# Linear attention plus mixture of experts: outputs kept feature-major, denominators from running sums of keys, their products shared by VectorE and GpSimd

## The chip, the cores and the metric

The kernel runs on the 8 cores of one Trainium2 chip, each with its own share of the tokens and no exchange between them. The metric is the device time of the slowest core, in microseconds (us). Engines are named as the profile does: PE is TensorE, DVE is VectorE, ACT is ScalarE, POOL is GpSimd, SP issues the transfers.

## The reference

x is (4, 1024, 128). A layer norm is followed by two branches whose results are added to x. All is float32.

```python
xn = layernorm(x)
q, k, v = heads(xn @ wq.T), heads(xn @ wk.T), heads(xn @ wv.T)      # 16 heads of 64
phi(t) = exp(t @ omega.T - 0.5 * sum(t * t)) / 8                    # 64 features
kv_cumsum = cumsum(phi(k) outer v, over tokens)
k_cumsum = cumsum(phi(k), over tokens)
out = phi(q) @ kv_cumsum
z = 1 / (sum(phi(q) * k_cumsum) + 1e-6)
attn = (out * z) @ wo.T + bo
# ffn: the two best of 8 experts for each token, softmax over the two logits
ffn = sum over experts of comb * ((silu(xn @ W1) * (xn @ W3)) @ W2)     # hidden 192
x + attn + ffn
```

## The kernel before, in words

**Split.** A core takes half of one sequence: 4 tiles of 128 tokens of its own (`OWN`), and the 4 tiles ahead of them (`FIRST_OWN`), which it reduces to the state that its own tokens start from. Eight steps (`STEPS`) go over the tiles. In each, PE makes raw keys and exponents of two halves (512 columns each), ACT squares and exponentiates, DVE sums squares (`norms`, L815) and subtracts half of them (`exponents`, L825). From step 4 on there are also values, raw queries (for their norms, `norms_q`, L839), transposes of the key features (`turn`, L1183) which DVE copies to `k_t` (`take_turn`, L834), and per tile the running state of all heads (`add_to_state`, L1170; ACT copies it to `state`, L637). DVE splits the query norms into a high and a low part (L846, L847), PE turns them, and `project_q` (L1116 to L1121) makes the exponents of the queries of a pair of heads; ACT makes `q_t` of them (L576).

**Products in parts.** Most float32 products run as three products of high and low parts (`three`, L1041 to L1043, 512 columns each). So the weights are split: POOL does this for w1, w3, wo and w2 (`split`: a copy L456, then a subtraction L458), from gate_done on, one after the other.

**The loop over the 8 pairs of heads.** For a pair PE makes `scores` (L1274: keys against queries, two heads in two row halves of the array), DVE multiplies by the causal mask (L944), PE makes `outputs` (L1285: queries against `state`; L1292: masked scores against `v_own`) token-major, with a column of ones per head that gives the denominator; DVE adds an epsilon, inverts and multiplies (`normalise`, L952, L953, L960); PE turns the result back (`turn_att`, L1308); ACT and DVE split it (L726, L970) and PE adds the output projection to bank Y. Beside this run the 12 blocks of the expert network: `up` (two threefold products), ACT's silu (L654), DVE's `hidden` (L978), POOL's weighting `hid_w` (L547), ACT's `hid_upper` (L733), DVE's `hid_lower` (L985), PE's `down`. `up(n)` has one pair of banks, H and G, and so waits for `hidden(n - 1)`.

**What sets the order.** The order on each engine is written out by hand; each engine runs its list in order and waits on semaphores. PSUM banks of the first part are handed out by a ring over the list `order` (banks 2 to 7); who takes a bank waits for whoever read it last.

## Time and profile before

| what | us |
|---|---|
| median of 3 runs | 152.79 (151.18 to 152.89) |
| the profiled execution, its own time | 152.67 |
| span of its slowest core (core 5), from first to last instruction | 150.8 |
| spans of the 8 cores | 147.9 to 150.8 |
| busy in that span: PE, DVE, ACT, POOL | 139.5, 91.1, 70.8, 60.1 |

The span is shorter than the time by what lies around it, 1.9 us. Busy times overlap. All times within the span are counted from the first instruction of the core.

### The profile page before, as it was taken

What the parts mean: (1) busy time and instruction counts of PE and PEld (TensorE: products, weight loads), DVE (VectorE), ACT (ScalarE), POOL (GpSimd) and SP (SyncE); (2) the same over time, 40 slices, a digit from 0 to 9 for tenths busy, and PEclk for the clock granted to TensorE, in tenths of its full rate; (3) what the DMA queues carried; (4) which work ended last, traced back from release to release, by engine and by line L of the source; (5) the groups of instructions that cost most, each with busy time, mean ns of one, the idle gap of its engine ahead of it and who ended that gap; (6) DMA issues with size and microseconds to landing.
All of it is one profiled execution on the core that took longest, in us unless ns stands there. A gap on an engine that the chain in (4) does not pass through costs nothing.

```text
span 150.8 us, 2555 instructions; the slowest of 8 cores (147.9 to 150.8 us)
## 1 busy us (share of the span) xinstructions
PE 139.5 (92%) x954; PEld 113.9 (76%) x954; DVE 91.1 (60%) x181; ACT 70.8 (47%) x132; POOL 60.1 (40%) x63
## 2 busy tenths in 40 slices
PE   6698899999999799997994999999999999999992
PEld 6576676477678688886873788879888797979881
DVE  1456989986585497785004457555484654757453
ACT  3044774786493987885635312124143231432110
POOL 6100389999910049999301220333222333213000
PEclk9999999999999999999999599999999999999999
DMA  4699991000000000013676840000000000000002
GB/s 96 176 211 328 322 289 52 2 0 0 2 0 4 0 2 4 4 20 55 131 179 125 185 126 23 0 0 0 0 4 0 0 2 0 4 0 2 0 0 70
DMA packets 9500, 9.13 MB, mean 61 GB/s; under 512 B 1136, under 2 KB 7952, under 8 KB 9488
## 3 DMA queue, kind: packets, MB, share of 16 engines
q1 hardware_dynamic: 9488, 8.97, 23.3%
q8 instruction: 7, 0.11, 0.3%
q14 instruction: 5, 0.04, 0.1%
HBM read 8.69 MB, written 0.28 MB: 59 GB/s over the span
## 4 chain that ended last, share of the span: by engine, by line
PE 72%; ACT 4%; DVE 3%; issue 1%; DVEq 0%; ACTq 0%
PE psum L1041 13%; PE psum L1043 12%; PE psum L1042 12%; PE psum L1292 9%; PE psum L1274 5%; PE psum L1285 5%; PE psum L1135 2%; PE psum L1308 2%; PE psum L1170 2%; PE psum L1183 2%; ACT state L637 1%; DVE xn L790 1%; PE psum L1121 1%; PE psum L1116 1%; PE psum L1118 1%; PE psum L1117 1%
## 5 line engine op out<-in xcount | busy, mean ns | idle before, releaser
L547 POOL TENSOR_TENSOR hid_w<-hid,expert_w 128x512 f32<-128x512 f32 x12 | 15.5, 1296 | 49.1 <-DVE hid L978 45.2
L978 DVE TENSOR_TENSOR hid<-psum,silu 128x512 f32<-128x512 f32 x12 | 8.3, 691 | 19.5 <-ACT silu L654 19.5
L733 ACT ACTIVATE hid_high<-hid_w 128x512 fp32r<-128x512 f32 x12 | 7.6, 632 | 23.8 <-POOL hid_w L547 23.8
L1292 PE MATMUL psum<-v_own,masked 128*128 128x65 f32 x128 | 15.2, 272 | 0.0
L1292 PEld LDWEIGHTS psum<-v_own,masked 128*128 128x128 f32 x128 | 14.9, 192 | 0.0
L654 ACT ACTIVATE silu<-psum 128x512 f32<-128x512 f32 x12 | 7.2, 597 | 16.4 <-PE psum L1043 16.4
L944 DVE TENSOR_TENSOR masked<-psum,causal 128x1024 f32<-128x1024 f32 x8 | 9.8, 1223 | 5.7 <-PE psum L1274 5.7
L1041 PE MATMUL psum<-x_high,w_high 128*128 128x512 f32 x24 | 10.3, 428 | 2.2 <-DVE hid L978 2.2
L825 DVE SCALAR_TENSOR_TENSOR arg<-half_norm,psum 128x512 f32<-128x512 f32 x16 | 10.9, 684 | 1.1
L609 ACT ACTIVATE phi<-arg 128x512 f32<-128x512 f32 x16 | 9.9, 626 | 3.2 <-DVE arg L825 3.2
L815 DVE TENSOR_REDUCE half_norm<-sq 128x8 f32<-128x512 f32 x16 | 10.8, 677 | 0.4 <-ACT sq L599 0.4
L599 ACT ACTIVATE sq<-psum 128x512 f32<-128x512 f32 x16 | 9.6, 597 | 2.6 <-PE psum L1043 2.0
L1274 PEld LDWEIGHTS psum<-q_t,k_t 64*128 64x128 f32 x128 | 8.4, 201 | 3.1 <-issue 2.8
L458 POOL TENSOR_TENSOR w_low<-w_raw,w_high 128x1536 fp32r<-128x1536 f32 x3 | 10.5, 3505 | 0.2
L515 POOL TENSOR_TENSOR phi_sum<-phi_sum,phi 128x512 f32<-128x512 f32 x8 | 10.2, 1292 | 0.4 <-ACT phi L609 0.4
L1274 PE MATMUL psum<-q_t,k_t 64*128 64x128 f32 x128 | 9.9, 298 | 0.0
L1043 PE MATMUL psum<-x_low,w_high 128*128 128x512 f32 x24 | 9.9, 412 | 0.0
L1042 PE MATMUL psum<-x_high,w_low 128*128 128x512 f32 x24 | 9.8, 407 | 0.0
L456 POOL CAST w_high<-w_raw 128x1536 fp32r<-128x1536 f32 x3 | 4.4, 1476 | 12.8 <-issue 12.8
L1285 PE MATMUL psum<-state,q_t 128*128 128x130 f32 x64 | 8.6, 277 | 0.0
L985 DVE TENSOR_TENSOR hid_low<-hid_w,hid_high 128x512 fp32r<-128x512 f32 x12 | 8.2, 682 | 0.4 <-ACT hid_high L733 0.4
L1041 PE MATMUL psum<-wk_high,x_high 128*128 128x512 f32 x16 | 7.5, 471 | 0.6 <-DVE wk_low L803 0.5
(164 smaller groups left out, 332.8 us busy)
## 6 DMA issues: line engine op xcount, KB each, us to landing
w_raw<-w SPq DMA_DIRECT2D x3, 768.0 KB, 10.2
expert_w<-gate_rows SPq DMA_DIRECT2D x8, 256.0 KB, 9.1
expert_w<-gate_rows SPq DMA_DIRECT2D x8, 128.0 KB, 9.3
wk_rows<-wk SPq DMA_DIRECT2D x2, 256.0 KB, 4.9
wq_rows<-wq SPq DMA_DIRECT2D x1, 512.0 KB, 7.8
wq_raw<-wq_t SPq DMA_DIRECT2D x2, 256.0 KB, 9.3
wv_full<-wv_t SPq DMA_DIRECT2D x2, 256.0 KB, 9.7
wo_raw<-wo_t SPq DMA_DIRECT2D x1, 448.0 KB, 12.7
```

The costliest lines, as they stand in the source:

```text
L458: nc.gpsimd.tensor_tensor(low_part[:, at], raw_part[:, at], high_part[:, at].bitcast(F32), ALU.subtract).then_inc(ready, 1)
L515: nc.gpsimd.tensor_tensor(phi_sum[:, at], phi_sum[:, at], phi[:, step % 2, at], ALU.add).then_inc(phi_summed, 1)
L547: nc.gpsimd.tensor_tensor(hid_w[:, n % 2, :], hid[:, n % 2, :], expert_w[:, n, :], ALU.mult).then_inc(weighted, 1)
L609: nc.scalar.activation(phi[:, step % 2, half * HALF:(half + 1) * HALF], arg[:, u % 2, :], ACT.Exp).then_inc(phi_ready, 1)
L815: nc.vector.tensor_reduce(half_norm[:, u % 2, :], sq[:, u % 2, :].rearrange("p (h d) -> p h d", d=HEAD), AX.X, ALU.add).then_inc(norm_read ...
L825: nc.vector.scalar_tensor_tensor(arg[:, u % 2, :].rearrange("p (h d) -> p h d", d=HEAD), half_norm[:, u % 2, :].unsqueeze(2).broadcast_to( ...
L1041: mm(dst, w_high, r_high, start=begin, stop=False, skip_group_check=not (begin and end))
L1042: mm(dst, w_low, r_high, start=False, stop=False, skip_group_check=not (begin and end))
L1043: return mm(dst, w_high, r_low, start=False, stop=end, skip_group_check=not (begin and end))
L1274: last = mm(psum[:, SCORES.start + h, at], k_t[of_head, pair, at], q_t[of_head, pair, at], start=True, stop=True)
L1285: mm(part, q_t[:, pair, t * P:(t + 1) * P], state[:, t, pair * PAIR_VAL:(pair + 1) * PAIR_VAL], start=(t % 2 == 0), stop=False, skip_group ...
L1292: last = mm(part[:, h * VAL:(h + 1) * VAL], masked[:, pair % 2, h, t, :], v, start=False, stop=True, skip_group_check=True)
```

## The change

Outputs are made feature-major (features on partitions, tokens in columns), so `turn_att` and the ones column go, and ACT and DVE read the output banks directly. The denominators come from elsewhere, for all heads at once ahead of the loop: DVE scans `k_t` along the tokens into `k_sums` (16 scans of 256 columns: `sum_keys(0, pair)` in steps 6 and 7, `sum_keys(1, pair)` behind the last `take_turn`), `k_sums` is multiplied by `q_t` (even pairs on DVE, `times_query`; odd pairs on POOL, ahead of all `hid_w`), PE sums over the features of each head (`sum_queries`), turns the sums, DVE inverts and splits them (`invert`), PE turns them back, and per pair PE spreads them over the features (`spread`) and DVE scales the queries by them (`scale_query`). The state has one bank and one copy; its denominators come by `prefix_z`. POOL makes a second table of heads, `head_rows`, behind the splits. The blocks of the experts are dealt out anew (`UPS`, `DOWNS`), five ups and three downs ahead of the loop.

```diff
+        SUM_BEHIND = {6: range(0, PAIRS // 2), 7: range(PAIRS // 2, PAIRS)}
-        BESIDE = 2
-        blocks_beside = [[n for n in range(BESIDE * pair, BESIDE * (pair + 1)) if n < BLOCKS] for pair in range(PAIRS)]
+        UPS = [[6], [7], [8], [9], [10], [11], [], []]
+        DOWNS = [[3, 4], [5, 6], [7], [8], [9], [10], [11], []]
...
@@ gpsimd, behind the split of w2
+            pool.wait_ge(q_raw_psum, HALVES * OWN)
+            nc.gpsimd.tensor_copy(head_rows[:, :].rearrange("p (h d) -> p h d", d=HEAD),
+                                  marks[:, :].unsqueeze(2).broadcast_to([P, HEADS, HEAD])).then_inc(heads_marked, 1)
+
+            for pair in range(1, PAIRS, 2):
+                pool.wait_ge(summed_to[1], pair + 1)
+                pool.wait_ge(q_ready, pair + 1)
+                nc.gpsimd.tensor_tensor(k_sums[:, pair, :], k_sums[:, pair, :], q_t[:, pair, :], ALU.mult).then_inc(q_sums_ready[1], 1)
...
@@ scalar
+            gate_unit(0)
+            gate_unit(1)
+            hid_upper(0)
+            gate_unit(2)
+            hid_upper(1)
+            gate_unit(3)
+            act.wait_ge(rec_turned, 1)
+            nc.scalar.activation(per_head_t[0:2 * HEADS, :], psum[0:2 * HEADS, REC_TURNED, :], ACT.Copy).then_inc(rec_ready, 1)
+            gate_unit(4)
+            hid_upper(2)
+            gate_unit(5)
...
@@ vector
+            def sum_keys(part, pair):
+
+                first_col, cols = part * SPAN // 2, slice(part * SPAN // 2, (part + 1) * SPAN // 2)
...
+                nc.vector.tensor_tensor_scan(out=k_sums[:, pair, cols], data0=one[:, 0:1].broadcast_to([P, SPAN // 2]),
+                                             data1=k_t[:, pair, cols], initial=initial, op0=ALU.mult,
+                                             op1=ALU.add).then_inc(summed_to[part], 1)
...
+            def scale_query(pair):
+
+                dve.wait_ge(rec_psum, pair + 1)
+                dve.wait_ge(q_sums_ready[pair % 2], pair // 2 + 1)
+                nc.vector.tensor_tensor(q_t[:, pair, :], psum[:, REC, :], q_t[:, pair, :], ALU.mult).then_inc(q_scaled, 1)
...
+            for pair in range(PAIRS):
+                sum_keys(1, pair)
+                if pair % 2 == 0:
+                    times_query(pair)
+                if pair >= PAIRS - 2:
+                    hidden(pair - PAIRS + 2)
+            hidden(2)
+            copy_den()
+            hid_lower(0)
+            invert()
+            hidden(3)
+            hid_lower(1)
+            scale_query(0)
+            hidden(4)
+            hid_lower(2)
+            mask(0)
+            scale_query(1)
+            hidden(5)
+            for pair in range(PAIRS - 1):
+                mask(pair + 1)
+                if pair + 2 < PAIRS:
+                    scale_query(pair + 2)
+                for n in DOWNS[pair]:
+                    hid_lower(n)
+                att_lower(pair)
+                for n in UPS[pair]:
+                    hidden(n)
...
@@ tensor
+            def sum_queries():
+
+                from_ring([DEN])
+                pe.wait_ge(consts, DEN_CONSTS)
+                for pair in range(PAIRS):
+                    pe.wait_ge(q_sums_ready[pair % 2], pair // 2 + 1)
+                    first_col = 2 * (PAIRS - 1 - pair)
+                    for t in range(OWN):
+                        last = mm(psum[t * GROUP:(t + 1) * GROUP, DEN, 0:P], to_head[:, first_col:first_col + GROUP],
+                                  k_sums[:, pair, t * P:(t + 1) * P], start=(pair == 0), stop=(pair == PAIRS - 1),
+                                  skip_group_check=True)
...
+                def read_state(t, bank, start):
+                    tok = slice(t * P, (t + 1) * P)
+                    for h in range(2):
+                        rows = slice(h * HEAD, (h + 1) * HEAD)
+                        mm(psum[rows, bank, tok], state[rows, t, pair * HEAD:(pair + 1) * HEAD], q_t[rows, pair, tok],
+                           start=start, stop=False, skip_group_check=True)
+
+                def add_values(t, bank):
+                    tok = slice(t * P, (t + 1) * P)
+                    for h in range(2):
+                        rows = slice(h * HEAD, (h + 1) * HEAD)
+                        last = mm(psum[rows, bank, tok], v_own[:, t, (2 * pair + h) * HEAD:(2 * pair + h + 1) * HEAD],
+                                  masked[:, pair % 2, h, t, :], start=False, stop=True, skip_group_check=True)
...
+            up(1)
+            up(2)
+            sum_queries()
+            up(3)
+            turn_den()
+            down(0)
+            up(4)
+            turn_rec()
+            down(1)
+            spread(0)
+            down(2)
             scores(0)
-            for pair in range(PAIRS):
...
+            spread(1)
+            up(5)
+            for pair in range(PAIRS - 1):
+                scores(pair + 1)
+                if pair + 2 < PAIRS:
+                    spread(pair + 2)
+                outputs(pair)
+                for n in UPS[pair][:1]:
+                    up(n)
+                for n in DOWNS[pair]:
+                    down(n)
                 if pair >= 1:
...
+                    output_projection(pair - 1)
+                for n in UPS[pair][1:]:
+                    up(n)
+            output_projection(PAIRS - 2)
+            outputs(PAIRS - 1)
```

The order on DVE in steps 6 and 7, before: the raw query norms (`q_norm`), the key norms (`half_norm`), the exponents (`arg`), the split of the query norms and the copies of the turned keys.

```order
L834 COPY k_t<-psum 128x4x128 x2
L839 TENSOR_REDUCE q_norm<-sq_q 128x8
L815 TENSOR_REDUCE half_norm<-sq 128x8
L825 SCALAR_TENSOR_TENSOR arg<-half_norm,psum 128x512
L846 CAST q_norm_parts<-q_norm 128x4x16
L847 TENSOR_TENSOR q_norm_parts<-q_norm,q_norm_parts 128x4x16
L815 TENSOR_REDUCE half_norm<-sq 128x8
L825 SCALAR_TENSOR_TENSOR arg<-half_norm,psum 128x512
L834 COPY k_t<-psum 128x4x128 x4
```

The same place of DVE now. The scans are listed as SCALAR_TENSOR_TENSOR on `k_sums`; their inputs in memory are `one` and `k_t`.

```order
L852 COPY k_t<-psum 128x4x128 x2
L883 SCALAR_TENSOR_TENSOR k_sums<-one,z_prefix,k_t 128x256 x4
L857 TENSOR_REDUCE per_head<-sq_q 128x8
L833 TENSOR_REDUCE half_norm<-sq 128x8
L843 SCALAR_TENSOR_TENSOR arg<-half_norm,psum 128x512
L864 CAST per_head_parts<-per_head 128x4x16
L865 TENSOR_TENSOR per_head_parts<-per_head,per_head_parts 128x4x16
L833 TENSOR_REDUCE half_norm<-sq 128x8
L843 SCALAR_TENSOR_TENSOR arg<-half_norm,psum 128x512
L852 COPY k_t<-psum 128x4x128 x2
L883 SCALAR_TENSOR_TENSOR k_sums<-one,z_prefix,k_t 128x256 x4
L852 COPY k_t<-psum 128x4x128 x2
```

Four scans stand ahead of the last query norm and four ahead of the last copy of turned keys.

On POOL, from the splits to the end, before:

```order
L458 TENSOR_TENSOR w3_low<-w3_raw,w3_high 128x1536
L456 CAST wo_high<-wo_raw 128x896
L458 TENSOR_TENSOR wo_low<-wo_raw,wo_high 128x896
L456 CAST w2_high<-w2_raw 128x1536
L458 TENSOR_TENSOR w2_low<-w2_raw,w2_high 128x1536
L547 TENSOR_TENSOR hid_w<-hid,expert_w 128x512 x12
```

and now:

```order
L477 TENSOR_TENSOR w3_low<-w3_raw,w3_high 128x1536
L475 CAST wo_high<-wo_raw 128x896
L477 TENSOR_TENSOR wo_low<-wo_raw,wo_high 128x896
L475 CAST w2_high<-w2_raw 128x1536
L477 TENSOR_TENSOR w2_low<-w2_raw,w2_high 128x1536
L559 CAST head_rows<-marks 128x1024
L565 TENSOR_TENSOR k_sums<-k_sums,q_t 128x512 x4
L574 TENSOR_TENSOR hid_w<-hid,expert_w 128x512 x12
```

The splits stay; one copy and four products come between them and the first `hid_w`.

## Rows read from the trace of the kernel before

**Rows 1.** The page: slowest core, and busy time of each engine.
```profile
span 150.8 us, 2555 instructions; the slowest of 8 cores (147.9 to 150.8 us)
...
PE 139.5 (92%) x954; PEld 113.9 (76%) x954; DVE 91.1 (60%) x181; ACT 70.8 (47%) x132; POOL 60.1 (40%) x63
```

**Rows 2.** Timeline of PE behind the first scores: start, us, instruction, idle before, releaser.
```profile
82.15 0.50 PE L1041 MATMUL psum<-x_high,w_high 128*128 128x512 f32 x1 [2.23 <-DVE hid L978]
```

**Rows 3.** The chain that ended last, one pair of the loop: start, us, what.
```profile
99.23 1.09 PE psum L1274 x16
...
101.68 0.23 PE psum L1043
101.91 0.44 PE psum L1308 x4
102.35 0.90 PE psum L1285 x8
103.24 1.73 PE psum L1292 x16
...
108.44 1.09 PE psum L1274 x16
```

**Rows 4.** Groups of instructions by line and shape: busy us, mean ns of one.
```profile
L547 POOL TENSOR_TENSOR hid_w<-hid,expert_w 128x512 f32<-128x512 f32 x12 | 15.5, 1296 | 49.1 <-DVE hid L978 45.2 <-issue 3.9
...
L944 DVE TENSOR_TENSOR masked<-psum,causal 128x1024 f32<-128x1024 f32 x8 | 9.8, 1223 | 5.7 <-PE psum L1274 5.7
...
L985 DVE TENSOR_TENSOR hid_low<-hid_w,hid_high 128x512 fp32r<-128x512 f32 x12 | 8.2, 682 | 0.4 <-ACT hid_high L733 0.4
...
L733 ACT ACTIVATE hid_high<-hid_w 128x512 fp32r<-128x512 f32 x12 | 7.6, 632 | 23.8 <-POOL hid_w L547 23.8
...
L1170 PE MATMUL psum<-v_own,phi 128*64 128x65 f32 x96 | 3.5, 224 | 0.9 <-ACT state L637 0.9
...
L1022 DVE TENSOR_TENSOR x_y<-psum,x_in_s 128x256 f32<-128x256 f32 x2 | 0.8, 420 | 0.2 <-PE psum L1373 0.2
```

**Rows 5.** Timeline of DVE in step 7: start, us, instruction.
```profile
62.34 0.69 DVE L839 TENSOR_REDUCE q_norm<-sq_q 128x8 f32<-128x512 f32 x1 [0.48 <-ACT sq_q L566]
...
64.41 0.49 DVE L846 CAST q_norm_parts<-q_norm 128x64 fp32r<-128x64 f32 x1
64.94 0.88 DVE L847 TENSOR_TENSOR q_norm_parts<-q_norm,q_norm_parts 128x64 fp32r<-128x64 f32 x1
...
66.50 0.69 DVE L825 SCALAR_TENSOR_TENSOR arg<-half_norm,psum 128x512 f32<-128x512 f32 x1
```

**Rows 6.** Timeline of POOL beside it.
```profile
61.34 3.51 POOL L458 TENSOR_TENSOR w_low<-w_raw,w_high 128x1536 fp32r<-128x1536 f32 x1
64.79 0.94 POOL L456 CAST wo_high<-wo_raw 128x896 fp32r<-128x896 f32 x1
65.81 2.10 POOL L458 TENSOR_TENSOR wo_low<-wo_raw,wo_high 128x896 fp32r<-128x896 f32 x1
67.84 1.48 POOL L456 CAST w_high<-w_raw 128x1536 fp32r<-128x1536 f32 x1
69.40 3.50 POOL L458 TENSOR_TENSOR w_low<-w_raw,w_high 128x1536 fp32r<-128x1536 f32 x1
```

**Rows 7.** DVE's normalising of x: ns of one (least, median, most), and a stretch.
```profile
L790 DVE TENSOR_SCALAR xn<-x_in_s,mv,rstd x8: 341/883/1303, 5.5 to 28.7; 128x128 f32<-128x128 f32 x8
...
22.56 2.29 DVE L790 TENSOR_SCALAR xn<-x_in_s,mv,rstd 128x128 f32<-128x128 f32 x2
```

**Rows 8.** Timeline of POOL in that stretch.
```profile
22.24 3.76 POOL L515 TENSOR_TENSOR phi_sum<-phi_sum,phi 128x512 f32<-128x512 f32 x3
```

**Rows 9.** Busy time by stretch: PE, PEld, DVE, ACT, POOL, granted PE clock, DMA share, GB/s.
```profile
82.15:84.15 2.00, 2.00 (x6) 1.51 (x6) 1.08 (x1) 0.59 (x1) 1.29 (x1) 0.61 0.92 132
84.15:86.40 2.25, 2.25 (x19) 1.63 (x17) 1.01 (x2) 0.64 (x2) 0.17 (x1) 0.59 0.84 216
```

**Rows 10.** The last instruction of the chain.
```profile
148.20 0.42 DVE x_out L1027
```

More of the change, by code:

```diff
@@ L296, in linear_attention_plus_moe @@
                     order.append(("fold", HALVES + half))
+                if step == PREFIX_STATE_STEP and half == 0:
+                    order.append(("z", 0))
             if step == GATE_STEP:
@@ L526, in _ @@
             sum_features(3)
-            for t in range(OWN):
-                constant(nc.gpsimd.memset(state[:, t, :], 0.0))
             pool.wait_ge(folded, 1)
@@ L935, in _ @@
                     gate_weights()
+                for pair in SUM_BEHIND.get(step, ()):
+                    sum_keys(0, pair)
             for half in range(HALVES):
@@ L1275, in scores @@
                 last.then_inc(score_psum, 1)
+            def sum_queries():
+                from_ring([DEN])
+                pe.wait_ge(consts, DEN_CONSTS)
+                for pair in range(PAIRS):
+                    pe.wait_ge(q_sums_ready[pair % 2], pair // 2 + 1)
[4 more added lines that the diff above has]
+                                  skip_group_check=True)
+                last.then_inc(den_psum, 1)
@@ new lines, in turn_den, with turn_rec @@
+            def turn_den():
+                from_ring([DEN_TURNED])
+                pe.wait_ge(den_copied, 1)
+                nc.tensor.transpose(psum[:, DEN_TURNED, 0:P], den[:, :], ident[:, :]).then_inc(den_turned, 1)
+            def turn_rec():
+                pe.wait_ge(rec_split, 1)
+                for t in range(OWN):
+                    last = nc.tensor.transpose(psum[0:2 * HEADS, REC_TURNED, t * P:(t + 1) * P], per_head_parts[:, t, :].bitcast(F32),
+                                               ident[:, :])
+                last.then_inc(rec_turned, 1)
@@ L1277, in outputs, with spread @@
+            def spread(pair):
+                if pair == 0:
+                    from_ring([REC])
+                    pe.wait_ge(heads_marked, 1)
+                    pe.wait_ge(rec_ready, 1)
+                else:
+                    pe.wait_ge(q_scaled, pair)
+                mm(psum[:, REC, :], head_rows[:, pair * P:(pair + 1) * P], per_head_t[:, :], start=True,
+                   stop=True).then_inc(rec_psum, 1)
             def outputs(pair):
+                bank = OUT[pair % 2]
                 if pair == 0:
-                    from_ring(range(OUT.start, OUT.stop))
-                else:
-                    pe.wait_ge(att_ready, pair)
@@ new lines, in add_values @@
+                def add_values(t, bank):
+                    tok = slice(t * P, (t + 1) * P)
+                    for h in range(2):
+                        rows = slice(h * HEAD, (h + 1) * HEAD)
+                        last = mm(psum[rows, bank, tok], v_own[:, t, (2 * pair + h) * HEAD:(2 * pair + h + 1) * HEAD],
+                                  masked[:, pair % 2, h, t, :], start=False, stop=True, skip_group_check=True)
+                    return last
+                if pair < PAIRS - 1:
+                    for t in range(OWN):
+                        read_state(t, bank, t == 0)
+                    pe.wait_ge(masked_ready, pair + 1)
+                    for t in range(OWN):
+                        last = add_values(t, bank)
+                    last.then_inc(out_psum, 1)
@@ L1299, in turn_att @@
                 else:
                     pe.wait_ge(att_low_ready, pair)
-                pe.wait_ge(att_ready, pair + 1)
-                for t in range(OWN):
-                    if pair == PAIRS - 1 and t == OWN // 2:
-                        last.then_inc(att_turned, 1)
-                        pe.wait_ge(att_ready, pair + 2)
-                    bank = LAST_ATT[t // (OWN // 2)] if pair == PAIRS - 1 else ATT
-                    last = nc.tensor.transpose(psum[:, bank, t * P:(t + 1) * P], att[:, pair % 2, t, :], ident[:, :])
@@ L1309, in turn_att @@
-                last.then_inc(att_turned, 1)
+                    for t in range(OWN):
+                        read_state(t, LAST_OUT[t // (OWN // 2)], t % (OWN // 2) == 0)
+                    pe.wait_ge(masked_ready, pair + 1)
+                    for i in range(2):
+                        for t in range(i * OWN // 2, (i + 1) * OWN // 2):
+                            last = add_values(t, LAST_OUT[i])
+                        last.then_inc(out_psum, 1)
             def output_projection(pair):
```

320 lines of the change are left out of this document (138 added, 182 removed).

## The prediction

> **What bounds the kernel now.** I read the page first: PE is busy for 139.5 of 150.8 us, DVE for 91.1, ACT 70.8, POOL 60.1 [rows 1]. The waits come next. Behind the queries PE waits once for another engine, 2.23 us for the first `hid`, from 79.92 to 82.15, with the first scores (1.2) ahead of it and the queries' products ending at 78.7 [rows 2]; the chain that ended last is then PE alone. One pair of the loop takes 108.44 - 99.23 = 9.2 us of it: scores 1.09, transposes 0.44, products with the state 0.90, with the values 1.73, and 21 products of 512 columns at 0.23 [rows 3]. So what leaves PE's list counts in full there, and what is put on DVE, ACT or POOL counts only where PE comes to wait for it. The timelines of DVE and POOL, read side by side, show the third thing, on which my forecast rests: the two get in each other's way.
>
> **Where DVE waits without a semaphore.** DVE's L847, a subtraction of 64 columns with both inputs in memory, took 0.88 us, from 64.94 to 65.82 [rows 5]. POOL's copy of wo ended at 65.73 [rows 6]. The cast ahead of it took 0.49 and ended at 64.90; POOL's subtraction for w3 ended at 64.85 [rows 5, 6]. A DVE instruction of the same kind and ten times the columns takes 0.68 [rows 4], so neither time is work. `xn`, 128 columns from memory, takes 341 ns at best and 1303 at worst, and two of them took 2.29 us beside three POOL instructions of 3.76/3 = 1.25 [rows 7, 8]: each waited for one whole POOL instruction, and POOL's next went in between. Exponents and norms, which have one input in memory or none, keep their 0.69 beside a busy POOL [rows 5].
>
> The Trainium skill (SBUF — State Buffer, "Who interferes with whom") states this as an exclusive lock for a whole instruction: VectorE with two inputs in SBUF against a GpSimd instruction that reads SBUF. The trace agrees for the subtraction (0.88 us). For the scan no row shows it; by the rule of the Trainium skill it falls under the lock, since `one` and `k_t` both lie in SBUF, and the sum is the one below. Without the lock the sum is that of my second rival.
>
> **Length of a scan.** No row shows one. DVE's 256 columns with one input in memory take 0.42 us, 512 with two take 0.68 [rows 4]. Those are my ends. A sum carried from column to column is unlikely to run faster than plain columns; I take the longer, and 0.6 from start to start (DVE's follow each other 0.08 sooner than their length). The other end takes off 0.25 each.
>
> The Trainium skill (DVE: opcode table, instruction layouts, handler registers and perf-mode slots, "Datapath and trigger behaviour") says that the built-in scan runs at half throughput. As an estimate from it, 256 columns cost what 512 plain ones do, 0.68 us; at full throughput the sum would be about 2 us less.
>
> **Part 1, up to step 6: nothing.** The state copy shrinks from four instructions to one, most of a wait of 0.9 (L1170 in [rows 4]); `prefix_z` adds 8 products with full weights, some 0.8 of PE. I set the two against each other, at 0, give or take 0.7.
>
> **Part 2, steps 6 and 7: +9.3 us.** DVE comes to its four first scans at 61.9. POOL is in w3's subtraction until 64.85 [rows 6]. Then they alternate as in rows 7 and 8, one scan for one POOL instruction: scan to 65.45, wo copy to 66.35, scan to 66.95, wo subtraction to 69.05, scan to 69.65, w2 copy to 71.1, scan to 71.7, and w2's subtraction runs to 75.2. Norms and exponents (62.34 to 64.41 before, 2.07) bring DVE to 73.8; the cast waits until 75.2; the subtraction behind it waits for the new `head_rows` copy (1024 columns, 1.0 by the rate of the w copies) until 76.2. The last norms and exponents end at 77.6 (1.4 behind that end, as from 65.82 to 67.19 before [rows 5]), the exponential 0.62 later, PE's transposes at 79.2. The queries' products begin there instead of at 69.9. Meanwhile PE stands still: it needs a bank that the exponents of unit 14 free, at 73.8, then the query norms at 76.2. These are stalls of about 6 and 2 us at a place where it had none over 1 us.
>
> **Part 3, the denominators ahead of the loop.** DVE copies turned keys to 78.8, scans four (no POOL work then) to 81.2, copies again to 82.4. Then seven scans and four products, 11 x 0.6 = 6.6, with POOL's products of pairs 1, 3 and 5 in between, 3 x 1.25: 92.75. `hidden(0)`, which released PE at 82.15 [rows 2], stands there, though its silu is ready at 91 (9.3 later than before). Scan 7 ends at 94.0, POOL's product of pair 7 at 95.3. Only then comes `hid_w(0)`, to 96.6. From there the chain goes through engines one at a time, each 0.6 to 0.7 for 512 columns [rows 4]: `hid_high(0)` and silu 2 on ACT, 97.8; `hidden(2)` 98.5; `up(3)`, six products at 0.23, 99.9; `turn_den` 100.4; four small steps of `invert` 101.3; `hidden(3)` 101.95; `up(4)` 103.4; `turn_rec` 103.9; copy on ACT 104.6; silu 4, `hid_high(2)` 105.9; `hid_low(2)` 106.95; `down(2)` 107.7; scores 108.9; mask (1.22 [rows 4]) 110.1; `scale_query(1)` 110.8. There the loop begins. `sum_queries` (64 instructions; by L1170, 3.5/96 = 0.036 each for 65 columns, they take 2.0 to 2.3; one after the other at 128 columns 6.8) lies in a wait; the higher end adds 3.
>
> **Part 4, the loop: 46.3 us.** Per pair: scores 1.18 with their entry, `spread` 0.23 + 0.1 for the change of tile, state and values 1.0 each, the blocks of the experts. The two 1.0 are the uncertain ones: 16 instructions each. Scores, which also run in two halves of the array at 128 columns, take 1.09 [rows 3]. The column halves of L1170 take 0.036 for 65 columns, less than the 0.054 of one after the other; at 128 columns twice the work gives about 1.0. Ends: 0.85 and 1.7. With one `up`, one `down` and one projection (12 products, 2.8) a pair takes 6.35. The seven turns hold 12, 15, four times 12, and 6 products (without `spread`): 6.35 + 7.05 + 25.4 + 4.65 = 43.45. Projection 6 and the last outputs add 0.7 + 2.1. DVE has some 3.7 us of work in a turn, ACT 1.9, POOL 1.3; they stay hidden. As before `up` waits for the preceding `hidden`, now a turn old.
>
> **Part 5, the end: 3.9.** The sum in bank Y closes ahead of the last outputs. Behind them: copy to `att_last`, its product, the addition, 1.7; from the end of `x_out` (148.62 [rows 10]) to the end of the span 2.2.
>
> **Part 6, the clock.** Behind the 2.2 us wait PE was granted 0.61 and 0.59 of 2.4 GHz over 2.0 and 2.25 us, so 1.2 GHz for most of it [rows 9]. That cost 1.7 us. The changed kernel has such waits at `up(2)`, `up(3)` and `down(2)`, and a longer one in step 7; what is slowed behind that one is hidden by DVE's chain. I add 1.7 once; the ends are 0 and 4.
>
> **Sum.** 110.8 + 46.3 + 3.9 + 1.7 = 162.7, against 150.8. The profiled time was 152.67, 1.9 above its span and 0.1 from the median 152.79, so 164.6.
>
> **The rivals.** All times are with the same 1.9.
>
> First, DVE keeps its turn over all four scans: it then waits for w3's subtraction only, then for single POOL instructions at the cast and behind. Following that through, step 7 ends about 4.4 and `hidden(0)` 3.5 sooner: 161. For it: the scans need no new semaphore between them. Against it: the two `xn` needed none either, and waited twice.
>
> Second, scans don't collide with POOL at all. Then the first four cost 2.4 less slack, 1 us at the queries; the chain of part 3 is fed by silu 0 at 82.4 and ends at 100.9; 100.9 + 46.3 + 3.9 + 1.7 = 152.8, so 154.7, no change that a measurement tells (2% is about what it can, 149.7 to 155.8). For it: no row has a scan. Against it: L847, the cast and `xn`.
>
> Third, the other side: no collision, scans at 0.42, state and values at 0.85 each and no fall of the clock. From 152.8: 1.2, 2.4 and 1.7 off, 147.5, so 149.4, faster. The place is part 3: with no wait at all the end is 78.7 + 13.0 (PE's own work ahead of the loop) + 46.3 + 3.9 = 141.9, so the 0.8 us saved per pair wins once waits and clock ahead of the loop cost under 8.9. For it: the loop is purely PE's and clearly shorter. Against it: `up(3)` needs POOL's first `hid_w` through ACT's list whatever the scans do.
>
> Worse is possible too: value products one after the other (+5), sums at 6.8 (+3), clock at 4 (+2): 170 and over.
>
> **How the numbers follow.** The forecast gets 0.62, DVE keeping its turn 0.12, no collision 0.17, the fast side 0.09. Slower by over 2% is 0.62 + 0.12 and a little of the third case's upper end, 0.75; within 2% 0.16; faster 0.09. The forecast's own range is 160 to 169. No collision begins at 153, and the fast side lies below; with the low end at 154 some 0.15 is left out there, and 170 leaves little above.
>
> **What would show it.** Scans of step 6 with recorded lengths up to 3 us that end where a POOL instruction ends; PE waiting some 6 us for `arg` at about 68; queries begun near 79; `hid_w(0)` near 95; the loop's turn at 6.3 to 6.4. Scans of one length beside w3's subtraction would make the main step wrong, a turn over 7 part 4.

## The result, and the profile after

The changed kernel takes 167.42 us (median; 165.65 to 174.1), against 152.69 for the kernel before beside it: a ratio of 1.095, with a 95% interval from 1.083 to 1.107. It is slower, by 14.7 us. In some executions, that of 174.1 us among them, the cores of one die show a lower granted clock; ratios and intervals leave such slow ones out, medians do not. The profiled execution took 167.27 us, with a span of 165.5 on its slowest core.

The page of the changed kernel has these lines where [rows 1] stand for before; the last two are 40 slices of PE's busy share and of its granted clock, in tenths:

```profile
span 165.5 us, 2764 instructions; the slowest of 8 cores (161.3 to 165.5 us)
...
PE 144.7 (87%) x1047; PEld 111.0 (67%) x1047; DVE 112.0 (68%) x190; ACT 67.3 (41%) x121; POOL 63.1 (38%) x68
...
PE   6797999999999999604999496689999999999993
...
PEclk9999999999978999965699959968999999999999
```

PE is busy for 5.2 us more in a span that is 14.7 longer. There are two holes in its row (a slice is 4.14 us), a deep one at 66 to 78 us and a shallow one from 91 to 112, each with a fall of the clock in it or behind it. The scans have a group of their own (busy us, mean ns):

```profile
L883 DVE TENSOR_TENSOR_SCAN k_sums<-one,z_prefix,k_t 128x256 f32<-128x256 f32 x8 | 11.6, 1504 | 0.1
```

A mean of 1504 ns hides two kinds. The timeline of DVE, to set beside [rows 5], shows them (start, us, instruction, idle before):

```profile
62.06 1.29 DVE L852 COPY k_t<-psum 128x512 f32<-128x512 f32 x2 [1.04 <-PE psum L1234]
63.49 8.88 DVE L883 TENSOR_TENSOR_SCAN k_sums<-one,z_prefix,k_t 128x256 f32<-128x256 f32 x4
72.29 0.65 DVE L857 TENSOR_REDUCE per_head<-sq_q 128x8 f32<-128x512 f32 x1
...
74.23 1.42 DVE L864 CAST per_head_parts<-per_head 128x64 fp32r<-128x64 f32 x1
75.68 0.97 DVE L865 TENSOR_TENSOR per_head_parts<-per_head,per_head_parts 128x64 fp32r<-128x64 f32 x1
...
79.15 2.67 DVE L883 TENSOR_TENSOR_SCAN k_sums<-one,z_prefix,k_t 128x256 f32<-128x256 f32 x4
...
83.10 0.75 DVE L883 TENSOR_TENSOR_SCAN k_sums<-one,k_sums,k_t 128x256 f32<-128x256 f32 x1
...
85.91 1.61 DVE L891 TENSOR_TENSOR k_sums<-k_sums,q_t 128x512 f32<-128x512 f32 x1
...
93.30 0.68 DVE L1030 TENSOR_TENSOR hid<-psum,silu 128x512 f32<-128x512 f32 x1
```

Four scans take 8.88 us at 63.49 and 2.67 us at 79.15. One by one, the first four are these:

```profile
63.49 3.39 DVE L883 TENSOR_TENSOR_SCAN k_sums<-one,z_prefix,k_t 128x256 f32<-128x256 f32 x1
...
66.80 1.35 DVE L883 TENSOR_TENSOR_SCAN k_sums<-one,z_prefix,k_t 128x256 f32<-128x256 f32 x1
...
68.07 2.50 DVE L883 TENSOR_TENSOR_SCAN k_sums<-one,z_prefix,k_t 128x256 f32<-128x256 f32 x1
...
70.49 1.88 DVE L883 TENSOR_TENSOR_SCAN k_sums<-one,z_prefix,k_t 128x256 f32<-128x256 f32 x1
```

POOL's own timeline beside it, for [rows 6]:

```profile
62.81 3.52 POOL L477 TENSOR_TENSOR w_low<-w_raw,w_high 128x1536 fp32r<-128x1536 f32 x1
66.27 1.33 POOL L475 CAST wo_high<-wo_raw 128x896 fp32r<-128x896 f32 x1
67.68 2.34 POOL L477 TENSOR_TENSOR wo_low<-wo_raw,wo_high 128x896 fp32r<-128x896 f32 x1
69.97 1.86 POOL L475 CAST w_high<-w_raw 128x1536 fp32r<-128x1536 f32 x1
71.90 3.69 POOL L477 TENSOR_TENSOR w_low<-w_raw,w_high 128x1536 fp32r<-128x1536 f32 x1
75.54 1.04 POOL L559 CAST head_rows<-marks 128x1024 fp32r<-128x1024 f32 x1
```

At 63.49 DVE finds POOL in w3's subtraction; at 79.15 POOL has nothing to do. POOL's instructions end at 66.33, 67.60, 70.02 and 71.83, and the four scans at 66.88, 68.15, 70.57 and 72.37: each ends 0.54 or 0.55 us behind one instruction of POOL. So the two take turns. POOL pays too: its copy for wo takes 1.33 here and 0.94 before, the one for w2 1.86 and 1.48. What PE makes of it, to set beside [rows 2, 3]:

```profile
74.37 1.12 PE L1234 MATMUL psum<-ident,phi 128*128 128x128 f32 x4 [5.43 <-DVE arg L843]
76.80 1.01 PE L1164 MATMUL psum<-ident,per_head_parts 128*32 128x128 f32 x4 [1.31 <-DVE per_head_parts L865]
...
80.37 0.78 PE L1172 MATMUL psum<-x_high,fq_high 128*128 128x512 f32 x1
...
94.03 0.50 PE L1097 MATMUL psum<-x_high,w_high 128*128 128x512 f32 x1 [2.43 <-DVE hid L1030]
95.66 3.52 PE L1338 MATMUL psum<-k_sums,to_head 128*32 128x128 f32 x64
...
108.27 0.50 PE L1097 MATMUL psum<-hid_high,w_high 128*128 128x512 f32 x1 [1.98 <-DVE hid_low L1037]
109.16 2.08 PE L1327 MATMUL psum<-q_t,k_t 64*128 64x128 f32 x16
...
113.61 1.16 PE L1327 MATMUL psum<-q_t,k_t 64*128 64x128 f32 x16
...
115.14 1.09 PE L1380 MATMUL psum<-q_t,state 64*64 64x128 f32 x16
116.16 1.09 PE L1387 MATMUL psum<-masked,v_own 128*64 128x128 f32 x16
```

The queries' products begin at 80.37, the loop at 113.61 with the scores of pair 1. From there to the end of the span it is 51.9 us, and in every experiment below that keeps the loop it is 51.9 to 52.1 on every core. So all that the experiments move lies ahead of the loop. The clock, by stretches of the changed kernel, as in [rows 9]:

```profile
46.00:50.00 4.00, 4.00 (x21) 3.47 (x22) 1.13 (x2) 0.60 (x1) 0.00 (x0) 0.72 0.00 0
50.00:52.00 2.00, 2.00 (x9) 1.32 (x9) 1.39 (x4) 1.60 (x3) 0.00 (x0) 0.72 0.00 0
...
75.50:79.50 4.00, 1.76 (x8) 1.19 (x9) 3.88 (x7) 1.56 (x3) 1.08 (x2) 0.50 0.74 142
...
95.60:99.00 3.40, 3.40 (x65) 2.90 (x64) 0.59 (x1) 1.62 (x3) 2.86 (x3) 0.51 0.20 26
...
113.60:161.00 47.40, 47.40 (x459) 36.68 (x458) 27.98 (x38) 13.99 (x24) 9.19 (x7) 1.00 0.01 1
```

**A ruler for the comparisons.** Before step 7 the cores and executions differ by up to 6 us: in a DMA wait near the start (1.1 us on the slowest core of the changed kernel, 3.7 on that of e4) and in the clock. All kernels have one instruction group in common shortly before the change takes hold: the 32 state products of step 6. These are the rows of it in the profiles of before, of the changed kernel and of the last experiment, each on its slowest core:

```profile
58.80 1.15 PE L1170 MATMUL psum<-v_own,phi 128*64 128x65 f32 x32
```

```profile
60.29 1.15 PE L1222 MATMUL psum<-v_own,phi 128*64 128x64 f32 x32
```

```profile
60.99 1.15 PE L1212 MATMUL psum<-v_own,phi 128*64 128x64 f32 x32
```

"Rest" below is a core's span minus the start of that group, as a mean over the eight cores. Before it is 91.4 (90.5 to 92.1), after 104.8 (103.9 to 105.3): 13.4 of the 14.7 us lie behind that mark. The other 1.3 are about what separates the marks of the two slowest cores, 60.29 - 58.80 = 1.5.

| kernel | median us, all runs | ratio to before, 95% | rest us |
|---|---|---|---|
| changed kernel | 167.42 | 1.095 (1.083 to 1.107) | 104.8 |
| e1_one_in_psum | 161.36 | 1.058 (1.055 to 1.062) | 98.9 |
| e2_products_on_vector | 165.51 | 1.085 (1.082 to 1.088) | 103.1 |
| e3_plain | 164.94 | 1.072 (1.068 to 1.077) | 103.5 |
| e4_thirds | 165.09 | 1.078 (1.075 to 1.081) | 102.9 |
| e5_scans_alone | 162.51 | 1.066 (1.050 to 1.082) | 100.4 |
| e6_both | 161.20 | 1.053 (1.038 to 1.067) | 97.5 |
| e7_behind_all | 164.18 | 1.075 (1.060 to 1.089) | 102.4 |
| e8_behind_vector | 164.75 | 1.077 (1.063 to 1.092) | 102.3 |
| e9_early | 165.72 | 1.082 (1.072 to 1.093) | 103.1 |
| e10_early_late | 164.89 | 1.087 (1.079 to 1.096) | 102.6 |
| e11_no_first_half | 159.82 | 1.049 (1.037 to 1.061) | 97.3 |
| e12_no_sums | 155.97 | no interval | 92.8 |

### The profile page after: what moved, and what is told of

It is laid out like the page before. It is cut to its first block, busy times and chain, and to the rows that moved or that the text cites. A ratio compares the mean times of both kernels' runs of the same rounds, so it can differ in the third digit from the quotient of the medians.

```text
span 165.5 us, 2764 instructions; the slowest of 8 cores (161.3 to 165.5 us)
## 1 busy us (share of the span) xinstructions
PE 144.7 (87%) x1047; PEld 111.0 (67%) x1047; DVE 112.0 (68%) x190; ACT 67.3 (41%) x121; POOL 63.1 (38%) x68
## 4 chain that ended last, share of the span: by engine, by line
PE 45%; DVE 5%; issue 1%; ACT 1%; DVEq 0%
PE psum L1097 7%; PE psum L1327 6%; PE psum L1098 6%; PE psum L1099 6%; PE psum L1387 5%; PE psum L1380 5%; PE psum L1363 2%; PE psum L1338 2%; DVE hid L1030 1%; PE psum L1234 1%; PE psum L1173 1%; PE psum L1172 1%; PE psum L1174 1%; PE psum L1177 1%; DVE k_sums L883 1%
## 5 line engine op out<-in xcount | busy, mean ns | idle before, releaser
L1097 PE MATMUL psum<-x_high,w_high 128*128 128x512 f32 x24 | 10.8, 449 | 3.7 <-DVE hid L1030 3.7
L883 DVE TENSOR_TENSOR_SCAN k_sums<-one,z_prefix,k_t 128x256 f32<-128x256 f32 x8 | 11.6, 1504 | 0.1
L1234 PE MATMUL psum<-ident,phi 128*128 128x128 f32 x32 | 5.9, 337 | 6.4 <-DVE arg L843 5.4
L565 POOL TENSOR_TENSOR k_sums<-k_sums,q_t 128x512 f32<-128x512 f32 x4 | 6.2, 1554 | 13.2 <-DVE k_sums L883 13.2
L536 POOL TENSOR_TENSOR phi_sum<-phi_sum,phi 128x512 f32<-128x512 f32 x8 | 10.1, 1280 | 1.7 <-ACT phi L636 1.6
L1327 PE MATMUL psum<-q_t,k_t 64*128 64x128 f32 x128 | 10.2, 304 | 0.0
L1234 PEld LDWEIGHTS psum<-ident,phi 128*128 128x128 f32 x32 | 4.4, 171 | 7.3 <-DVE arg L843 5.7
L1097 PEld LDWEIGHTS psum<-x_high,w_high 128*128 128x128 f32 x24 | 4.6, 193 | 6.8 <-DVE hid L1030 4.9
## 6 DMA issues: line engine op xcount, KB each, us to landing
w_raw<-w SPq DMA_DIRECT2D x3, 768.0 KB, 10.1
expert_w<-gate_rows SPq DMA_DIRECT2D x8, 128.0 KB, 10.1
```

The costliest lines, as they stand in the source:

```text
L536: nc.gpsimd.tensor_tensor(phi_sum[:, at], phi_sum[:, at], phi[:, step % 2, at], ALU.add).then_inc(phi_summed, 1)
L883: nc.vector.tensor_tensor_scan(out=k_sums[:, pair, cols], data0=one[:, 0:1].broadcast_to([P, SPAN // 2]), data1=k_t[:, pair, cols], initia ...
L1097: mm(dst, w_high, r_high, start=begin, stop=False, skip_group_check=not (begin and end))
L1234: last = nc.tensor.transpose(bank[:, i * P:(i + 1) * P], phi[:, step % 2, pair * P:(pair + 1) * P], ident[:, :])
L1327: last = mm(psum[:, SCORES.start + h, at], k_t[of_head, pair, at], q_t[of_head, pair, at], start=True, stop=True)
```

## The experiments

**Is it the memory of the second input?** e1 changes where the scan's constant 1 is read from for the first halves: PSUM instead of SBUF. VectorE copies it there once, early.

```diff
+ then(nc.vector.tensor_copy(psum[:, 1, 0:1], one[:, :]))
...
+ ones = psum[:, 1, 0:1] if part == 0 else one[:, 0:1]
- data0=one[:, 0:1].broadcast_to([P, SPAN // 2]),
+ data0=ones.broadcast_to([P, SPAN // 2]),
```

> The changed kernel, but the factor 1 of the eight scans of steps 6 and 7 is read from PSUM (bank 1, free there) and not from SBUF, so that they have one input in SBUF; nothing else moves. Theory of the collision (DVE with two inputs in SBUF waits for whole POOL instructions): each scan of step 6 takes 0.7 us beside the splits, the four 2.7 us and not 8.9, the products of the queries begin near 72 us and not 80, and the time is 157 us, 9 to 11 below 167.4. Rival, the scans are long by themselves or whatever their inputs: they stay at 2.2 us each and the time at 167. Rival, the time is lost in the chain ahead of the loop and swallows what step 7 gives back: queries at 72, time above 163.

DVE's timeline in e1:

```profile
60.91 2.67 DVE L887 TENSOR_TENSOR_SCAN k_sums<-psum,z_prefix,k_t 128x256 f32<-128x256 f32 x4
...
65.45 1.40 DVE L864 CAST per_head_parts<-per_head 128x64 fp32r<-128x64 f32 x1
66.88 1.40 DVE L865 TENSOR_TENSOR per_head_parts<-per_head,per_head_parts 128x64 fp32r<-128x64 f32 x1
```

Beside the same subtraction of POOL (60.23 to 63.75 in e1) the four scans now take 2.67 instead of 8.88 us, the same as without any POOL work. That settles the cause of the long scans: both inputs in SBUF, and POOL at work. The whole gave 5.9 us of rest, where I expected about 10. The scans became 6.2 us shorter and the queries' products begin 5.8 us sooner behind the mark (14.3 against 20.1 us); before it was 11.1. Part of what is left are the two rows of 1.40: the cast of the query norms reached POOL's `wo_low`, the subtraction its `w2_high`, each of them a wait for one POOL instruction for 0.2 us of work. The cast has one input in SBUF only, and waits all the same. On the slowest core the queries' products began at 71.99 and ran their first two pairs at the lower clock.

**Is it the scan?** e3 replaces the eight first-half scans by plain products of the same two inputs (`one` and `k_t`, 256 columns); the sums are not the reference's.

```diff
- nc.vector.tensor_tensor_scan(out=k_sums[:, pair, cols], data0=one..., data1=k_t[:, pair, cols], ...)
+ nc.vector.tensor_tensor(k_sums[:, pair, cols], one[:, 0:1].broadcast_to([P, SPAN // 2]), k_t[:, pair, cols], ALU.mult)
```

> The changed kernel with the eight scans of steps 6 and 7 replaced by plain products of the same two inputs in SBUF, 256 columns (the sums of the first half of the tokens are left out). Theory of the collision: it has to do with the inputs and not with the scan, so the four of step 6 still take one POOL instruction each, about 8 us and not 8.9, and the time falls by 1 to 2 us, to 166. Rival, the scan itself is what blocks or is blocked: they take 0.4 us each, and the time falls to 157.

```profile
64.27 8.02 DVE L884 TENSOR_TENSOR k_sums<-one,k_t 128x256 f32<-128x256 f32 x4
...
79.12 1.42 DVE L884 TENSOR_TENSOR k_sums<-one,k_t 128x256 f32<-128x256 f32 x4
```

The plain products wait as the scans did (8.02) and take 1.42 for four where nothing is in the way. So the scan is not the point, two inputs in SBUF are. It gained 1.3 us of rest, where 1 to 2 of the time were expected. The rows give the price of the scan as well: 2.67 for four against 1.42. As my prediction quoted the Trainium skill (DVE: opcode table, instruction layouts, handler registers and perf-mode slots, "Datapath and trigger behaviour"), a scan runs at half the throughput; the trace agrees.

**Do they take turns?** e4 cuts POOL's splits into pieces of at most 512 columns.

```diff
+ for i in range(0, blocks, 4):
+     at = slice(i, min(blocks, i + 4))
```

> The changed kernel with POOL's splits of w1, w3, w2 cut in three pieces each and that of wo in two, of 512 columns or less; the same work in shorter instructions. Theory of the collision with turns taken one for one: a scan waits for a piece of 0.5 or 1.25 us and not for one of 0.9 to 3.5, the four of step 6 take 5.5 to 6.5 us and not 8.9, the queries begin 4 to 5 us sooner, and the time falls by 4 to 5. Rival, DVE keeps its turn or POOL all of its own: no change in the wait for the whole run of pieces, time within 1 us of 167.4.

```profile
66.17 4.62 DVE L885 TENSOR_TENSOR_SCAN k_sums<-one,z_prefix,k_t 128x256 f32<-128x256 f32 x4
...
76.77 4.48 DVE L885 TENSOR_TENSOR_SCAN k_sums<-one,z_prefix,k_t 128x256 f32<-128x256 f32 x4
```

The four scans come down to 4.62, and POOL's pieces between them alternate 1.02, 1.56, 1.01, 1.53 us: one scan, one piece. A scan waits for what is left of one POOL instruction, and no longer. But POOL's list now lasts until 83.3, so the next four scans, free in the changed kernel (2.67), take 4.48 too, and only 1.9 us of rest are gained where I expected 4 to 5: what was won in step 6 was given back in step 7.

**The collision alone.** e5 is the kernel before, with four scans in step 6 that nobody reads.

```diff
+ if step == 6:
+     for pair in range(PAIRS // 2):
+         nc.vector.tensor_tensor_scan(out=xn[:, 2 * pair:2 * pair + 2, :]..., data0=xt_own[:, 0:1].broadcast_to(...),
+                                      data1=k_t[:, pair, 0:SPAN // 2], initial=0.0, op0=ALU.mult, op1=ALU.add)
```

> The kernel before, with nothing of the change but four scans of 256 columns on VectorE behind the feature turns of step 6 (their results are not used). By my theory they collide with GpSimd's splits as in the changed kernel: some 8 to 9 us for the four instead of 2.7, the norm work of unit 14 that is queued behind them late by as much, the cast and the subtraction of the query norms held as well, and the time 157 to 159 us. By the rival, that scans cost their own length wherever they stand, 2.7 us of which part is hidden: 153 to 155 us.

DVE's and then PE's timeline in e5:

```profile
61.88 8.99 DVE L939 TENSOR_TENSOR_SCAN xn<-xt_own,k_t 128x256 f32<-128x256 f32 x4
```

```profile
72.87 1.11 PE L1188 MATMUL psum<-ident,phi 128*128 128x128 f32 x4 [5.44 <-DVE arg L825]
```

Four instructions with 2.7 us of work cost the old kernel 9.0 us of rest (100.4 against 91.4), 9.5 of median, by the same wait of 5.4 us that PE has in the changed kernel. Nothing else of the change is needed for most of its loss. It is more than I expected (4 to 6): behind the mark the queries' products begin at 19.3 us, against 11.1 before, so 8.2 of the 9.0 us are there already.

**The second collision.** e2 puts all eight products of sums and queries on VectorE; e6 does that and e1's edit.

```diff
-                if pair % 2 == 0:
-                    times_query(pair)
+                times_query(pair)
```

> The changed kernel with all eight products of key sums and queries on DVE, none on POOL. Theory of the collision: DVE's even products took 1.6 us each because they waited for a product of POOL, so four more of 0.65 cost hardly more than those waits (2.9 us), hid(0) stands where it did within 1 us, but the first hid_w begins 1.5 to 2 us sooner since POOL's last product is gone; time 2 to 3 us below 167.4. Rival, POOL takes load off DVE as meant: DVE's chain grows by 2.6 us, and the time stays or grows by 1 to 2.

> The changed kernel with the ones of the first-half scans read from PSUM and all eight products of sums and queries on VectorE. If the two collisions (scans with the splits in steps 6 and 7; products with GpSimd's products behind the last turn) are independent terms on one path, their gains add: 161.4 less 1.9, 159.5 us, first hidden product at 83.7 us. If the second gain was only slack that the first one left, 161.4 us as with the first alone.

In e2 seven of the eight products take 0.69, where every other one took 1.6; the last still takes 1.60, beside the first `hid_w` of POOL. The first `hidden` waits for its silu now and stands where it did, 33.3 us behind the mark against 33.0, but no product of POOL is ahead of the first `hid_w` any more. By rest the gain is 1.7 us. In e6 it is 7.3 for both, where 5.9 and 1.7 make 7.6: they add. By the medians of e1 and e6 (161.36 and 161.20; 159.5 was expected) no gain shows, and their intervals overlap; the second collision is a matter of 1 to 2 us. e6 is the fastest version here that computes everything, and still 5.3% over the kernel before.

**Away from the splits.** e7 moves all first-half scans behind the last turn; e8 also has the products on VectorE.

```diff
-        SUM_BEHIND = {6: range(0, PAIRS // 2), 7: range(PAIRS // 2, PAIRS)}
+        SUM_BEHIND = {}
...
+            for pair in range(PAIRS):
+                sum_keys(0, pair)
             for pair in range(PAIRS):
                 sum_keys(1, pair)
```

> The changed kernel with all sixteen scans behind the last turn; none stands between the feature units. By my theory: the query norms are split as early as in the kernel before (VectorE's cast about 64.5 us, queries' products from about 70 us at the full clock), the first scan still meets one split and the other seven take 0.67 each, so the first hidden product is at 87 to 88 us instead of 93.3 and the time 161 to 163 us, about as e1_one_in_psum although eight scans more stand on the path. By the rival, that the sums cost VectorE's time wherever they stand, 167 us or more.

> e7_behind_all with all eight products of sums and queries on VectorE: nothing is left on GpSimd beside them once the splits are through. By my theory 1.9 us less than e7_behind_all, 159 to 161 us, and still 4% over the kernel before, because the chain ahead of the loop and the longer turn of the loop remain. If it comes to under 157 us, I have put too much on those two.

DVE's and then PE's timeline in e7:

```profile
69.98 8.70 DVE L883 TENSOR_TENSOR_SCAN k_sums<-one,z_prefix,k_t 128x256 f32<-128x256 f32 x8
```

```profile
68.93 0.47 PE L1174 MATMUL psum<-x_high,fq_high 128*128 128x512 f32 x1
...
89.43 0.79 PE L1099 MATMUL psum<-x_high,w_high 128*128 128x512 f32 x1 [9.97 <-DVE hid L1030]
```

The queries' products begin at 68.93, 10.2 us behind the mark (11.1 in the kernel before), and PE loses nothing up to 79.5. Then it waits 9.97 us for the first `hidden`, which is behind 15 scans and four products in VectorE's list. Rest falls by 2.4 only; the expectation of 161 to 163 missed. The move was not clear of the splits either: the eight scans took 8.70 us where twice 2.67 is 5.3, as the first two met `w2_low` and `head_rows`. e8's products on VectorE bring nothing more, where 159 to 161 was expected: from the second scan of pair 0 to `hidden(0)` VectorE needs 9.7 us there for seven scans and seven products (80.15 to 89.84), and 10.1 in e7 for seven scans and four products, three of them blocked (78.61 to 88.69). The rival held in part here: in both, PE waits for what VectorE has to do between the last turn and the first `hidden`.

**The order ahead of the loop.** e9 takes e6 and moves `hidden` 0 to 2 behind the sums of pairs 4, 6 and 7, the first silu ahead of two query exponents, and `up(3)` ahead of `sum_queries`. e10 adds a wait ahead of POOL's split of wo, for the query norms' split.

```diff
-                if pair >= PAIRS - 2:
-                    hidden(pair - PAIRS + 2)
+                if pair in (4, 6, 7):
+                    hidden((4, 6, 7).index(pair))
...
             up(2)
-            sum_queries()
             up(3)
+            sum_queries()
```

> e6_both with another order ahead of the loop: ScalarE's first sigmoid product before the last two query exponents, VectorE's hidden products 0, 1 and 2 behind the sums of pairs 4, 6 and 7, TensorE's products up(2) and up(3) before sum_queries. By my theory the wait of TensorE for the first hidden product (3.4 us in e6_both) goes, sum_queries still waits for VectorE's last product at 89 to 90 us, and behind it only the chain of the denominators is left, 7 to 8 us to the first scores instead of 13: loop 4 to 5 us earlier, 156 to 158 us. By the rival, that the sums on VectorE and what follows them set the time whatever stands ahead, 160 to 161 us.

> e9_early with GpSimd's splits of wo and w2 behind the split of the query norms (a wait ahead of them). By my theory the cast and the subtraction of the query norms run at 0.49 us and 0.88 us or less instead of 1.40 each, TensorE begins the queries' products near 70 us at the full clock, and the later splits meet the first one or two two-input scans behind the last turn: 1 to 2 us less than e9_early, 155 to 156 us. By the rival, that VectorE's sums end last and that the collision only moves onto them: the same as e9_early.

```profile
91.75 0.79 PE L1096 MATMUL psum<-x_high,w_high 128*128 128x512 f32 x1 [4.92 <-DVE hid L1031]
```

A miss (156 to 158 was expected): 5.6 us more rest than e6. VectorE's last product ends at 91.1, but `up(3)` waits for `hidden(2)` behind it and then runs at the lower clock for 2.9 us, in front of `sum_queries`. I had put work that waits into the one chain that could not wait, and the chain behind it stayed as long: from the copy of the denominators (96.77) to the first scores (106.88) 10.1 us, in e6 from 91.97 to 102.04 also 10.1. In e10 the cast and the subtraction of the norms take 0.19 and 0.23 us, and PE's queries begin at the full clock, as foreseen; two instructions behind the last turn are blocked instead (2.27 and 1.35), and rest falls by 0.5. The rival of its expectation held: the collision only moved.

**What is left without the sums.** e11 leaves out the eight first-half scans, and its products read the keys themselves; e12 leaves out all scans and products, and `sum_queries` reads the query features.

```diff
-                for pair in SUM_BEHIND.get(step, ()):
-                    sum_keys(0, pair)
...
+ (e12)          mm(psum[t * GROUP:(t + 1) * GROUP, DEN, 0:P], to_head[...], q_t[:, pair, t * P:(t + 1) * P], ...)
```

> The changed kernel without the eight first-half scans of steps 6 and 7 (the products read the keys themselves; the denominators are not the reference's). If the scans in steps 6 and 7, with what they collide with, cost the 9 to 10 us that e5_scans_alone shows, 157 to 158 us; what is left over the kernel before is then the chain of the denominators ahead of the loop and the longer loop, 4 to 5 us. If the chain behind the last turn sets the time whatever came before it, 161 us or more.

> The changed kernel without any of the 16 scans and 8 products of sums and queries: sum_queries reads the query features themselves, so the denominators are not the reference's; the chain behind it (copy, turn, inverse, turn, spread, scaled queries) and the feature-major loop stay as they are. By my theory TensorE begins the queries' products at 70 us as in the kernel before, the first hidden product comes at 81 to 82 us instead of 93.3, and the chain to the loop and the longer turns use up what the dropped normalisations gave: loop about 13 us earlier than in the changed kernel, 152 to 155 us, within 2% of the kernel before. By the rival, that the chain ahead of the loop and the longer turns themselves cost the 7.6 us that e11_no_first_half leaves, 158 us or more. Under 150 us, and the new layout alone would be a gain that the sums hide.

DVE's and then PE's timeline in e12; the row of PE is the first scores:

```profile
82.76 1.29 DVE L1023 TENSOR_TENSOR hid<-psum,silu 128x512 f32<-128x512 f32 x2 [10.49 <-ACT silu L664]
```

```profile
97.64 2.04 PE L1317 MATMUL psum<-q_t,k_t 64*128 64x128 f32 x16
```

e11's rest is 97.3, e12's 92.8, before 91.4. Of e12's four times one is 170.2 and the others lie from 153.73 to 156.26, so its median is given without an interval. Its profiled execution has a span of 153.6 with the mark at 60.99, 2.2 later than before. The 13.4 us of rest thus come apart: first-half scans 7.5, second-half scans and products 4.5, the new layout with the whole chain of the denominators 1.4 (e12's cores lie from 91.0 to 94.1, so this last part is the least sure). The 7.5 can be split once more: e1, which makes the first-half scans without their collision and leaves the products on POOL as e11 does, has 98.9. So 5.9 of it go with the scans' collision, and 1.6 stay when only that is gone. That e6, which makes the first halves too, has the rest of e11 (97.5 and 97.3) doesn't show that they are free: e11 still has the products' collision, which was worth 1.7 in e2. The 4.5 hold that collision as well.

## Why the prediction was right

The forecast was 164.6 us, slower; it is 167.42, inside the range. By its own steps:

1. **Waiting without a semaphore** was right, and it is the largest single cause: e1, e3, e4 and e5 each show it in another way. As the prediction had it from the Trainium skill (SBUF — State Buffer, "Who interferes with whom"), VectorE with two inputs in SBUF excludes a GpSimd instruction that reads SBUF; the trace agrees, with 8.88 us for four scans beside POOL's splits and 2.67 with one input in PSUM.
2. **Length of a scan**: taken 0.68 with 0.6 from start to start, measured 0.73 to 0.75 and 0.65.
3. **Part 1, nothing**: nothing by work, but this execution lost 1.6 us there. DVE comes to its first scan at 63.49 and not at 61.9; PE was granted 0.72 of its clock for 6 us from 46 to 52 (0.28 of 6 is 1.7), while it was busy throughout. e1 has 1.00 there, with the same instructions, and so has core 1 of this same execution. Three of the eight cores of the changed kernel have this fall and none of the kernel before; whether the change has a part in it is not shown.
4. **Part 2, +9.3 us**: from the first scan to the queries' products I had 79.2 - 61.9 = 17.3 us; it is 80.37 - 63.49 = 16.9. The scans end at 72.3, the wait for `arg` is 5.43 (some 6 expected), that for the norms 1.31 (2 expected). The four scans alternate with POOL as in the working; the first rival, that VectorE keeps its turn over all four, is refuted by these rows, as is the second, no collision.
5. **Part 3, the chain**: `hidden(0)` begins at 93.30 (92.75), `hidden(2)` ends at 99.10 (98.5), the loop begins at 113.61 (110.8). Up to `hidden(2)` the working is 0.6 off although everything began 1.6 later, so the stretch on VectorE was about 1.0 shorter than I had it; that the two errors cancel is luck. `sum_queries`, 3.52 us at the lower clock, ended with `hidden(2)` at 99.1 and so stayed in a wait, barely. Of the 2.8 us, 0.6 are there by then and 1.3 at the end of `hid_low(2)` (108.2 for 106.95), which stood on VectorE behind `scale_query(0)` and `hidden(4)`; another 1.0 comes with the first scores, 2.08 instead of 1.1 at the lower clock behind that wait (111.24 for 108.9), and the last 0.5 with `up(5)`, which PE ran until 113.5 behind them and which the chain of part 3 did not have. The term for the clock (part 6, 1.7) was meant for such a stretch; with it the forecast had the loop at 112.5, so this part is 1.1 short.
6. **Part 4, the loop**: a turn takes 120.13 - 113.61 = 6.52 us, 6.35 foreseen; state and values 1.02 from start to start, 1.0 foreseen. Loop and last outputs are 161.2 - 113.6 = 47.6, against 46.3. Behind part 1 this is the term with the largest error, 1.3 us, most of it 0.17 a turn over seven turns.
7. **Part 5**: 165.5 - 161.15 = 4.4 against 3.9.
8. **What the loss is made of** the prediction had only in time order. The experiments split it by cause, and there I leaned too much on the collision: I expected 157 without it (e1) and 159.5 without both (e6), and 161.4 and 161.2 came. Second-half scans and products still cost 4.5 us in e11, their own collision included. Every version run here is slower than the kernel before; with both collisions the loss of rest is 13.4 us, in e6, with most of both gone, 6.1.

The parts add up: of the 2.8 us by which the span misses its sum (165.5 for 162.7), 1.1 come ahead of the loop, 1.3 in it and 0.4 behind it.

One stretch is long in every version: some 10 us pass between the copy of the denominators and the first scores. The steps' own durations (copy 0.29, turn 0.27, inverse 1.20, turn 0.60, copy 0.57, spread 0.47, scaled queries 0.69) add to 4.1. Most of the rest is PE's order, read from the changed kernel: the copy is done at 99.55 and its turn begins at 100.67, behind `up(3)`; the inverse is split at 102.29 and its turn begins at 104.45, behind `up(4)`, which waited for `hidden(3)`; the queries are scaled at 107.02 and the scores begin at 109.16, behind `down(2)`, which waited for `hid_low(2)`. These are 5.4 us. Whether another order makes the stretch short is not shown: the one that was tried, e9, was still 10.1. A version that beats the kernel before was not found. e12's 92.8 says that one would have to make the sums nearly free, and shorten that chain besides.

## What to carry to other kernels

Before an instruction with two inputs in SBUF, or a cast such as that of the query norms, is put into VectorE's list, look at what GpSimd does at that time: the price is not the instruction's length but what is left of GpSimd's, once for each such instruction (four scans: 8.88 us for 2.67 of work), and it is paid by whatever is queued behind. If it must stand there, let one input come from PSUM, or have GpSimd's list done first. Shorter pieces on GpSimd shorten each wait and lengthen the time in which the two can meet: in e4 the eight scans took 4.62 + 4.48 us instead of 8.88 + 2.67, and that gained only 1.9 us. And when a step on a busy engine's list is made cheaper, ask what else the waiting engine waits for: in e7 the 9 to 10 us that PE no longer lost in step 7 came back as a wait of 9.97 us for the next thing in VectorE's list.

## What the runs showed of the hardware that I had not expected

- GpSimd is held as well, by the shorter instructions of VectorE: its copy for wo takes 1.33 us between two scans and 0.94 before, its product of sums and queries 1.66 beside a product of VectorE and 1.29 alone.
- A cast with one input in SBUF is held too: that of the query norms, 64 columns, takes 1.42 us beside POOL's subtraction and 0.19 in e10, where POOL waits meanwhile. Reductions (0.65 to 0.67) and `arg`, with one input in PSUM (0.69), are not.
- PE's clock was granted at 0.72 for 6 us on the slowest core (first two rows of the clock's fence) while PE was busy for all of these 6 us, and at 1.00 on core 1 of the same execution and in e1, with the same instructions there. Of the two levels, 1.2 and 2.4 GHz, that is the lower one for 56% of the time. What PE did just before it fell:

```profile
44.53 1.15 PE L1200 MATMUL psum<-wv_full,x_phi 128*64 128x64 f32 x32
45.61 1.95 PE L1209 MATMUL psum<-flag,phi_sum 128*128 128x1 f32 x16
```
